# V of the neighbouring tiles subtracted behind its product, with other queues, banks and orders in an attention and feed-forward block

**Profile.** The page is one execution under the profiler, slowest core; times in us unless marked ns, Lnnn a source line. Parts: engine busy times, 40 slices in busy tenths (PEclk is TensorE's granted clock), DMA queues, the critical chain, the costliest instruction groups (busy, mean ns, idle before and its releaser), DMA issues.

```text
span 225.7 us, 4444 instructions; the slowest of 8 cores (221.1 to 225.7 us)
## 1 busy us (share of the span) xinstructions
PE 207.1 (92%) x1229; PEld 183.0 (81%) x1229; DVE 168.8 (75%) x314; ACT 150.5 (67%) x356; POOL 78.1 (35%) x80
## 2 busy tenths in 40 slices
PE   6848999899879999999988999999999997998994
PEld 3738998798779998989987798999898785786783
DVE  4099889778687787868778796877899757776544
ACT  2357778376998787887868879777778578422210
POOL 3010045233424624232453443525562603320500
PEclk9965999999999999999999999999999999999999
DMA  4899457415347462472655526372377603000002
GB/s 121 237 338 322 153 193 293 142 53 173 100 128 248 138 240 86 118 260 97 195 186 180 175 107 185 129 248 67 123 211 255 217 22 93 0 4 0 0 3 93
DMA packets 12381, 33.47 MB, mean 148 GB/s; under 512 B 1595, under 2 KB 2371, under 8 KB 12358
## 3 DMA queue, kind: packets, MB, share of 16 engines
q1 hardware_dynamic: 9232, 27.53, 36.7%
q10 hardware_dynamic: 3126, 5.66, 8.4%
HBM read 32.65 MB, written 0.54 MB: 147 GB/s over the span
## 4 chain that ended last, share of the span: by engine, by line
PE 62%; ACT 10%; issue 9%; DVE 8%; DMA 4%; POOL 4%; ACTq 1%; DVEq 0%; POOLq 0%
PE pP L327 8%; PE pP L329 7%; PE pP L328 7%; PE pY L327 6%; PE pY L328 6%; PE pY L329 6%; PE pS L392 6%; DMA xs<-x_tiles 4%; PE pAv L327 3%; PE pAv L329 3%; PE pAv L328 3%; PE pTr L416 3%; ACT pr L663 2%; ACT rB L634 2%; POOL pr L1182 1%
## 5 line engine op out<-in xcount | busy, mean ns | idle before, releaser
L1176 POOL TENSOR_SCALAR_AFFINE_SELECT pm<-pT 128x512 fp32r<-128x512 f32 x32 | 33.4, 1043 | 69.5 <-ACT pT L654 42.6
L843 DVE TENSOR_TENSOR wr<-stage,wr 128x1024 fp32r<-128x1024 f32 x44 | 54.5, 1245 | 3.9 <-ACT wr L623 3.7
L623 ACT CAST wr<-stage 128x1024 fp32r<-128x1024 f32 x44 | 46.1, 1056 | 0.4 <-issue 0.2
L327 PE MATMUL pP<-hT,wr 128*128 128x256 f32 (+1 forms) x128 | 39.2, 307 | 1.7 <-DVE hT L952 1.7
L329 PE MATMUL pP<-hT,wr 128*128 128x256 f32 (+1 forms) x128 | 38.0, 297 | 0.0
L328 PE MATMUL pP<-hT,wr 128*128 128x256 f32 (+1 forms) x128 | 38.0, 297 | 0.0
L327 PEld LDWEIGHTS pP<-hT,wr 128*128 128x128 f32 x128 | 24.9, 195 | 2.1 <-issue 2.1
L1189 POOL TENSOR_TENSOR rB<-rB,tabQ 128x512 f32<-128x512 f32 x16 | 21.0, 1314 | 14.3 <-ACT rB L634 14.2
L663 ACT ACTIVATE pr<-pS,mx 128x128 f32<-128x128 f32 x64 | 22.6, 366 | 3.8 <-DVE mx L881 3.6
L327 PE MATMUL pY<-wr,oT 128*128 128x512 f32 x60 | 23.8, 397 | 1.2 <-DVE oT L890 1.2
L328 PEld LDWEIGHTS pP<-hT,wr 128*128 128x128 f32 x128 | 25.0, 195 | 0.0
(11 more groups left out here) (224 smaller groups left out, 490.4 us busy)
## 6 DMA issues: line engine op xcount, KB each, us to landing
stage<-weight_pieces SPq DMA_DIRECT2D x44, 512.0 KB, 4.3
mod_late<-wmod_blocks ACTq DMA_DIRECT2D x16, 256.0 KB, 3.5
mod_first<-wmod_blocks SPq DMA_DIRECT2D x8, 256.0 KB, 9.7
stage<-weight_pieces SPq DMA_DIRECT2D x4, 256.0 KB, 9.9
xs<-x_tiles SPq DMA_DIRECT2D x2, 256.0 KB, 4.1
grow<-gate_rows ACTq DMA_DIRECT2D x1, 512.0 KB, 3.8
tabK<-rope_tables SPq DMA_DIRECT2D x1, 384.0 KB, 9.2
xs<-x_tiles ACTq DMA_DIRECT2D x1, 256.0 KB, 9.0
```

The costliest lines, as they stand in the source:

```text
L327: nc.tensor.matmul(o, hi_l, hi_r, start=start, stop=False, skip_group_check=True)
L623: nc.scalar.copy(wr[:, n % RING, 0, :], stage[:, n % STAGES, :]).then_inc(w_hi, 1)
L843: nc.vector.tensor_tensor(wr[:, n % RING, 1, :], stage[:, n % STAGES, :], wr[:, n % RING, 0, :], ALU.subtract).then_inc(w_lo, 1)
L1176: last = nc.gpsimd.affine_select(out=pm[:, part], in_=pT[:, part], compare_op=op, fill=0.0, base=0, pattern=[[0, G], [sign, P]], channel_m ...
```

**Old kernel.**

- median of 3 runs: 225.14 us
- profiled execution, its own time: 227.37 us
- its span, slowest core (core 0): 225.7 us
- spans of cores 0 to 7: 225.7, 221.1, 224.4, 223.3, 223.4, 223.8, 223.8, 222.6 us
- granted TensorE clock, cores 0 to 7: 0.975, 0.989, 0.977, 0.985, 0.992, 1.0, 0.992, 0.99
- PE busy, core 0: 207.1 us (92%)
- DVE busy, core 0: 168.8 us (75%)
- ACT busy, core 0: 150.5 us (67%)
- POOL busy, core 0: 78.1 us (35%)
- PE busy from 60 to 180 us, core 0: 115.90 of 120 us
- first key product (L327), core 0 and core 5: at 18.03 and 14.43 us

**Reference program.**

```python
# x [2, 1024, 512], 32 query heads, 8 key/value heads of 128, window 128
mod = (_silu(c) @ wmod).reshape(2, 6, 1, -1)
sa, ca, ga, sb, cb, gb = mod[:, 0], ..., mod[:, 5]
ga = (2 * (ga >= 0) - 1) * jnp.maximum(jnp.abs(ga), 0.25)      # gb alike
h = _layernorm(x) * (1 + ca) + sa
q, k = _rope(h @ wq), _rope(h @ wk)
v = h @ wv
scores = q k^T * 128 ** -0.5, allowed where (j <= i) & (j > i - 128)
x = x + ga * (softmax(scores) @ v) @ wo
h = _layernorm(x) * (1 + cb) + sb
x1, x2 = jnp.split(h @ w12.T + b12, 2, axis=-1)
x = x + gb * ((silu(x1) * x2) @ w3.T + b3)
```

**Change tried.**

- V of tiles 0 and 2 is projected from h itself, as V of tile 1 is. ScalarE copies V of tile 1 to `v_own` as well, and VectorE subtracts it from the other tiles' product in PSUM (`difference`), ahead of the split in high and low part. `d32` and `dT` go; V of tile 1 now comes ahead of that of tile 0 everywhere.
- All three tiles of x are asked for on the sync queue. ScalarE normalises all three; VectorE did the last. The addition of 1 to the scale goes to GpSimd. The load of the table for the exponential moves from ahead of the normalisation to behind the first block of h.
- The warm-up transposes of TensorE behind the first broadcast are 7 and not 22, with 3 more behind the transposes of tile 1 and 6 more behind those of tile 2.
- The banks of the first projections, and the order on ScalarE and VectorE around them, are others: the projection of query ("Q", 1, 0) is in bank 1, not 2; that of V of tile 1 in the first half of `pS`.
- In the last units one weight piece is split a unit later, ScalarE's normalisation of unit 14 comes behind its first split, and the gate product of the second tile comes ahead of the feed-forward scaling of the first.

```diff
-          (33, 34, 35), (36, 37, 38), (39, 40), (41, 42), (43, 44)]
+          (33, 34, 35), (36, 37, 38), (39, 40), (41,), (42, 43, 44)]
-BANK = [0, 1, 2, 3, 4, 5, 0, 1, 2] + [(j + 1) % 2 for j in range(len(FIRST_JOBS) + 1, len(JOBS) + 1)]
+DIFFERENCE = {name: v for v, name in enumerate(n for n in JOBS if n[0] == "V" and n[1] != 1)}
+BANK = [0, 1, 2, 3, 4, 5, 6, 0, 1, 0, 2] + [j % 2 for j in range(len(FIRST_JOBS) + 2, len(JOBS))]
-WARM_UP = (8, 22)
+WARM_UP = (8, 7, 3, 6)
...
-                    if t != 1:
-                        pe.wait_ge(d_done, 1)
-                    source = [hT[:, i, :, P:2 * P] if t == 1 else dT[:, i, :, t // 2, :] for i in range(2)]
+                    source = [hT[:, i, :, t * P:(t + 1) * P] for i in range(2)]
...
+                for _ in range(WARM_UP[2] if t == 1 else WARM_UP[3] if t == 2 else 0):
+                    nc.tensor.transpose(pY1[:, 0:P], ident[:], ident[:])
...
-                act.wait_ge(job_pe, JOB[name] + 1)
+                if t == 1:
+                    act.wait_ge(job_pe, JOB[name] + 1)
+                    nc.scalar.copy(v_own[:, first:first + width], bank(JOB[name])[:, 0:width])
+                else:
+                    act.wait_ge(v_diff, DIFFERENCE[name] + 1)
...
-            act.dma_start(xs[:, 1, :], xs_in[1]).then_inc(x_s[1], 16)
...
-            nc.scalar.activation(spare[:, 0:1], ones32[:, 0:1], ACT.Exp)
-            for t in range(TILES - 1):
+            for t in range(TILES):
...
+                act.wait_ge(mod_done, 2 * k + 2)
...
+                if k == 0:
+                    nc.scalar.activation(spare[:, 0:1], ones32[:, 0:1], ACT.Exp)
...
-            act.wait_ge(d_sub, 1)
-            nc.scalar.copy(dT[:, 0], d32[:]).then_inc(d_hi, 1)
...
-                if u == UNITS - 2:
-                    normalise(u)
                 split(SPLITS[u][0])
...
-                if u in ACT_NORMS and u not in SOONER:
+                if u in ACT_NORMS:
                     normalise(u)
...
+            def difference(name):
+                _, t, part = name
+                first, width = V_COLS[part]
+                dve.wait_ge(job_pe, JOB[name] + 1)
+                dve.wait_ge(v_hi, VALUE["V", 1, part] + 1)
+                o = bank(JOB[name])[:, 0:width]
+                nc.vector.tensor_tensor(o, o, v_own[:, first:first + width], ALU.subtract).then_inc(v_diff, 1)
...
             for k in range(KT):
                 first_mod(0, k)
-                if k == 0:
-                    normalise_last()
-                first_mod(1, k)
-                dve.wait_ge(mod_done, 2 * k + 1)
-                nc.vector.tensor_scalar(modc[:, CA + k:CA + k + 1], modc[:, CA + k:CA + k + 1], 1.0, None, ALU.add
-                                        ).then_inc(mod_one, 1)
                 if k:
                     h_lo(k - 1)
+                else:
+                    offset(2)
+                first_mod(1, k)
                 keys_lo(k)
             h_lo(KT - 1)
-            nc.vector.tensor_tensor(d32[:], tiles_of(h32[:])[:, :, 0::2, :], tiles_of(h32[:])[:, :, 1, :].unsqueeze(2).to_broadcast([P, KT, 2, P]),
-                                    ALU.subtract).then_inc(d_sub, 1)
...
-            dve.wait_ge(d_hi, 1)
-            nc.vector.tensor_tensor(dT[:, 1], d32[:], dT[:, 0], ALU.subtract).then_inc(d_done, 1)
...
             result_lo(15)
+            second_gate()
             second_mod(0)
             second_base()
...
-            for t in (0, 2):
+            for t in range(TILES):
                 sp.dma_start(xs[:, t, :], xs_in[t]).then_inc(x_s[t], 16)
```

More of the change, by code:

```diff
@@ L64 @@
 SPLITS = [(8, 9), (10, 11, 12), (13, 14), (15, 16), (17, 18, 19), (20, 21), (22, 23), (24, 25), (26, 27), (28, 29, 30), (31, 32),
-          (33, 34, 35), (36, 37, 38), (39, 40), (41, 42), (43, 44)]
+          (33, 34, 35), (36, 37, 38), (39, 40), (41,), (42, 43, 44)]
 FIRST_JOBS = [("K", h) for h in range(4)] + [("Q", 0, 0), ("Q", 0, 1), ("V", 1, 0), ("V", 0, 0), ("Q", 1, 0)]
-EXTRA = {0: ("V", 2, 0), 1: ("K", 4), 3: ("K", 5), 5: ("V", 0, 1), 6: ("V", 1, 1), 7: ("V", 2, 1), 9: ("K", 6), 10: ("K", 7),
+EXTRA = {0: ("V", 2, 0), 1: ("K", 4), 3: ("K", 5), 5: ("V", 1, 1), 6: ("V", 0, 1), 7: ("V", 2, 1), 9: ("K", 6), 10: ("K", 7),
          11: ("Q", 7, 1)}
-LATE_JOBS = {12: [("V", 0, 2), ("V", 1, 2)], 13: [("V", 2, 2)]}
+LATE_JOBS = {12: [("V", 1, 2), ("V", 0, 2)], 13: [("V", 2, 2)]}
 SLOT_JOBS = [([("Q", (u + 3) // 2, (u + 1) % 2)] if u < UNITS - 4 else []) + ([EXTRA[u]] if u in EXTRA else [])
@@ L207, in build @@
         pm = over("pm", "early", 0, [P, 2, G, P], F32R)
-        d32 = over("d32", "early", 24 * D, [P, KT, 2, P], F32)
-        dT = over("dT", "early", 8 * KT * P, [P, 2, KT, 2, P], F32R)
+        v_own = over("v_own", "early", 8 * KT * P, [P, NKV * DH], F32)
         xhat = over("xhat", "qT", 16 * D, [P, TILES, D], F32)
@@ L251, in build @@
         gate_tr, gate_cp, gate_out, gate_row, gate_b3 = (sem(n) for n in ("gate_tr", "gate_cp", "gate_out", "gate_row", "gate_b3"))
[L252 to L257, removed]
+        ln_stat, ln_mom, ln_var, ln_rstd, ln_off, ln_norm, ln_tr, ln_act, ln_hi, h_done = (sem(n) for n in (
+            "ln_stat", "ln_mom", "ln_var", "ln_rstd", "ln_off", "ln_norm", "ln_tr", "ln_act", "ln_hi", "h_done"))
+        job_pe, rope_swap, rope_cos, rope_sin, rope_done, v_diff, v_hi, v_done = (sem(n) for n in (
+            "job_pe", "rope_swap", "rope_cos", "rope_sin", "rope_done", "v_diff", "v_hi", "v_done"))
         (u_scores, u_halo, u_merge, u_max, u_exp, u_rsum, u_norm, u_trans, u_phi, u_plo, u_mask, u_av, u_ohi, u_olo,
@@ L281, in bank @@
         def bank(j):
-            return [pP0, pP1, pY0, pY1, pAv, pTr][BANK[j]]
+            return [pP0, pP1, pY0, pY1, pAv, pTr, pS[:, 0:512]][BANK[j]]
         def rope_b(r, rows=slice(0, P)):
@@ L301, in flat @@
             return x.rearrange("p h q -> p (h q)")
-        def tiles_of(x):
-            return x.rearrange("p k (t c) -> p k t c", c=P)
         def part_of(piece, part, lo, width):
@@ L387, in scores @@
                     pe.wait_ge(u_exp, u)
+                else:
+                    pe.wait_ge(v_done, VALUE["V", 1, 0] + 1)
                 for c in range(CHUNKS):
@@ L425, in out_proj @@
                 if g == 0:
-                    pe.wait_ge(rope_done, ROPE[(("Q", 1, 0), ("K", 3))[t]] + 1)
+                    pe.wait_ge(v_done, VALUE["V", 2, 0] + 1)
+                    pe.wait_ge(rope_done, ROPE["K", 3] + 1)
                 if u == UNITS - 1:
@@ L460, in _ @@
             for t in range(TILES):
[L461 to L464, removed]
+                pe.wait_ge(ln_norm, t + 1)
                 for k in range(KT):
@@ L722, in _ @@
             swap(("Q", 0, 1))
-            swap(("K", 2))
             split(6)
             value_hi(("V", 1, 0))
+            swap(("K", 2))
             swap(("K", 3))
@@ L932, in _ @@
             stats(1)
+            moments(1)
             offset(0)
-            moments(1)
+            variance(1)
             stats(2)
-            variance(1)
             moments(2)
+            offset(1)
             variance(2)
[L939 to L944, removed]
             def first_mod(i, k):
@@ L982, in _ @@
             split(5)
-            dve.wait_ge(d_hi, 1)
-            nc.vector.tensor_tensor(dT[:, 1], d32[:], dT[:, 0], ALU.subtract).then_inc(d_done, 1)
             cosines(("Q", 0, 0))
+            cosines(("Q", 0, 1))
             rope_add(("Q", 0, 0))
-            cosines(("Q", 0, 1))
+            split(6)
+            rope_add(("Q", 0, 1))
+            value_lo(("V", 1, 0))
             cosines(("K", 2))
-            rope_add(("Q", 0, 1))
-            split(6)
-            value_lo(("V", 1, 0))
+            difference(("V", 0, 0))
             rope_add(("K", 2))
@@ L1015, in take @@
                 if name[0] == "V":
+                    if name[1] != 1:
+                        difference(name)
                     value_lo(name)
@@ L1082, in second_norm, with second_gate, second_base @@
                     nc.vector.tensor_tensor(x1[:, t, at], x1[:, t, at], xhat2[:, t, at], ALU.add).then_inc(s_x1, 1)
-            def second_base():
+            def second_gate():
                 dve.wait_ge(u_out, LAST_OUTS[1] + 1)
                 nc.vector.tensor_tensor(x1[:, 1, :], pY[1][:], grow[:, 0, :], ALU.mult).then_inc(s_gated, 1)
+            def second_base():
                 dve.wait_ge(s_gated, GATED[1])
@@ L1205, in _ @@
                 nc.gpsimd.tensor_tensor(mv[:, t, 3:4], mv[:, t, 2:3], half[:, 0:1], ALU.pow).then_inc(ln_rstd, 1)
+            for k in range(KT):
+                pool.wait_ge(mod_done, 2 * k + 1)
+                nc.gpsimd.tensor_tensor(modc[:, CA + k:CA + k + 1], modc[:, CA + k:CA + k + 1], ones32[:, 0:1], ALU.add
+                                        ).then_inc(mod_one, 1)
             def split(n):
```

**Effect.** The kernel now needs 2.7% more time.

The change made the kernel slower: 231.26 us (median of 7 runs, 230.7 to 232.75) against 225.37 us of the kernel before in the same comparison (7 runs), a ratio of 1.0269 with a 95% interval of 1.0232 to 1.0307. The forecast was 221.7 us.

The account below looks back on a forecast made before the run. TensorE, busy 92% of the span, was taken to bound the kernel, leaving gaps in the opening and last units and the slowest core. Sum: 225.1 - 2.0 - 1.2 + 0.3 - 0.5 = 221.7 us, range 219.7 to 224.2.

Parts of the forecast that it names:

- six subtractions and three copies: In the units: subtractions behind products (0.4 to 0.7 us each) and copies fall mostly where VectorE has free time, costing nothing.
- x on one queue: Opening: all x on the sync queue starts core 0 some 3 us sooner; worth 2.0 us until another core sets the time.
- Bank and lighter opening: Opening: query 1 gets a bank free long before, and VectorE and ScalarE work goes out; counted 1.2 us.
- Half clock in the keys: Key projection: fewer warm-up transposes may leave products at 0.32 instead of 0.17 us; 0.3 us taken back.
- The end: Last units: the gate product of 0.69 us leaves the path ahead of the 0.9 us wait for xhat; 0.5 us gained.
- The rival in the prediction: Table load and low clock hold keys back 3 us while V's banks stall units: about 226.5 us; chance of slower 0.05.

Follow-up runs that it names:

- second traces: Changed kernel and kernel before, both unmodified, each traced again on one chip: 230.28 us (4 runs), ratio 1.0194, and 226.86 us (1 run).

**Why the prediction was wrong.**

**The main cause.** The kernel went from 225.37 to 231.26 us because the subtraction of V, 0.43 us long, stands in the middle of a chain in unit 13. ScalarE handles the V product of tile 2 ahead of the exponentials of that unit. Before, it could do so as soon as TensorE was done. Now it waits for VectorE's subtraction, which comes behind the row maxima, two low parts and a weight split. ScalarE stood 4.4 us, the exponentials were late, and TensorE waited 3.91 us for the bank of the scores. With nothing but the exponentials of unit 13 moved ahead of that part of V, the changed kernel took 225.92 us, 0.9985 of the kernel before and not 1.0269. With the subtraction alone put in the kernel before, it took 232.36 us (1.0247), with the same wait of 3.90 us.

**The step that failed** is the one that priced the six subtractions and three copies at nothing, "mostly in units where VectorE has a fifth of its time free". The durations were right (0.43 to 0.70 us) and so was the free share: VectorE's busy time went from 168.8 to 170.1 us, between the two slowest cores' pages. A share of free time says nothing of an operation that two engines hand to each other three times (TensorE's product, VectorE's difference, ScalarE's high part, VectorE's low part) when each takes it in its place in a fixed order. The six of them made ScalarE wait 11.7 us on core 0. I should have laid the new wait into ScalarE's list for each unit that has a V job, and looked for what stands behind it: in unit 13 it is the exponentials. In the other units a query or V of tile 1 is the first job and the exponentials stand ahead of the subtracted V; there TensorE shows no wait of that size, but the step from unit 8 to unit 9, behind the subtraction listed in unit 7, is longer too, 10.7 us on every core against 9.5 to 10.1.

**Units 13 to 15 in full.** This part of the span grew from 13.5 to 19.6 us on cores 0 and 1, by 6.1 (18.4 to 19.9 us over all cores of two traces). With the exponentials first it is 15.7 to 16.5 us, so some 2.4 us stay. About half of that is in the step from 13 to 14 (8.3 us, not 7.1). There the row maxima come 1.6 us later than before (core 0), in the main behind a weight piece that ScalarE rounded late, after 1.76 us of waiting for the subtraction of unit 12. The other half is in the step from 14 to 15 (7.7 us in the mean, not 6.5), where ScalarE waits 2.6 to 3.3 us for the write of the split bias, which it issues behind V. Both chains are read from traces, and neither was taken away in a run.

The clock has a small part. Behind the 3.91 us wait the granted clock was 0.50 (1.2 GHz) for up to 5 us. The step from 14 to 15 took 8.1 us in the mean of the changed kernel's cores and 7.7 us with the exponentials first, where the clock stayed full, so the half clock cost some 0.4 us at most. The Trainium skill, page "TensorE: Matmul & The Clock Gate", section "What's actually happening", says that the throttled state is the default and that activity releases it; the trace agrees, with 1.00 before the wait and 0.50 behind it.

**The opening: gained, by another term than the first one counted, and mostly lost again by unit 13.** I took 2.0 us for x on one queue and 1.2 us for the bank of query 1 with the work that leaves the opening, and gave 0.3 back for the clock, 2.9 in sum. Each kernel was traced twice. The first scores moved from 42.2 and 41.8 to 40.3 and 39.3 us in the mean of the cores, by 2.2; the latest core of the second traces moved from 44.3 to 40.3.

- *x on one queue, 2.0 us: not shown.* The first key product starts 1.3 us sooner (13.9 and not 15.2 us, means over two traces). But the kernel before with only the subtraction of V changed, and x still on two queues, has its first scores at 40.2 us, and at 39.4 with the exponentials of unit 13 moved too, as early as the changed kernel. I also took the late start as a trait of core 0; core 2 had it too (44.3 us), and in the second trace it was core 3.
- *Bank and lighter opening, 1.2 us: right in kind, too small.* The same kernel with the subtraction alone shows a wait for that bank of 0.2 to 0.6 us instead of 0.6 to 2.8, with the bank as it was: the work on the difference of h that left VectorE's list made most of that wait, and it is 3.5 us on core 0 (1.22 and 2.31 us), not the 2.6 that I took. The 2.2 us are there without any new bank. In the changed kernel, putting the old banks back cost 0.6%, 1.2 to 1.4 us, with a wait of 1.6 us.
- *Half clock in the keys, 0.3 us back: it came out the other way.* Between 10 and 25 us, 5 and 6 of the 8 cores of the kernel before had a lowered clock, and 2 of 8 in each trace of the changed kernel.

By the scores of unit 13 little of it is left: they start at 164.2 us before and 163.6 after (second traces, means). The step from 8 to 9 took back 1.1 us of the 2.5. So the sum was wrong in taking a gain of the opening as a gain of the whole, with the subtractions free in the units behind it.

**The end: right, undersized.** I counted 0.5 us for the gate product; from the scores of unit 15 to the end it is 42.2 to 42.4 us instead of 44.3, so 1.9 us. With the subtraction alone it stayed at 44.1 to 44.3, so the gain is of the orders in the last units. Which of them makes it was not run alone.

**The rival in the prediction.** It saw a slower kernel at 226.5 us, through the load of the exponential's table and the low clock in the keys and through banks of V. The direction came true by another way: the keys were not held back, and the long wait is for the exponentials of unit 13.

**The clock of 0.81** was no part of the prediction. It was seen in both traces of the changed kernel, at different times and on different cores, and in none of the other six traces. Where it lasted longest it cost 3 to 4 us: units 0 to 13 took 127.5 us on cores 6 and 7 of the first trace and 123.8 to 124.8 on the others, and the end 46.2 instead of 42.3 us on cores 4 and 5 of the second. The slowest core of the second trace got 1.8 us longer by it. A low clock on two cores is no trait of the change alone: in an untraced execution of the kernel before, cores 2 and 3 had a mean granted clock of 0.86 and took 236.5 and 234.7 us, the other six 219.8 to 225.3. What sets it off stays open. The Trainium skill, page "TensorE: Matmul & The Clock Gate", section "Seeing it yourself", tells of a peak-current limit at 13/16 of the clock (0.81) that takes a whole die; the level agrees, but in the second trace cores 4 and 5 had 0.81 while 6 and 7 of the same die had 1.00.

**The sum as it came out**, by the second traces, means of the eight cores: opening -2.5, units 0 to 13 +1.9, units 13 to 15 +5.7, end -1.0 (-2.0 but for the two cores with 0.81), together +4.1 us, beside 4.4 us in the measured times of the same comparison (ratio 1.0194). With the exponentials of unit 13 first it is -2.8, +2.1, +2.4 and -1.8, together nothing, as measured (0.9985, interval 0.9944 to 1.0025). So even with the long wait gone the units lose what the opening and the end gain, and the kernel is no faster than before.

**What to carry to other kernels.**

When an operation is moved from ahead of a product to behind it, its price is not its duration but the place of the handover in each engine's fixed order: write down, for each unit, what stands behind the new wait on the engine that waits, and whether that work frees a buffer which TensorE needs. Where it does, put the work that frees the buffer first; here one swapped order was worth 1.7 to 2.8% of the time. A free share of a fifth on an engine is no room for something that another engine waits for. And a gain at the start counts only as far as it is still there at the end: read the start of a late stage before and after, not only that of the first.

**What was not expected of the hardware.**

- The clock of 0.81 in long stretches, up to the 42 us from 184 to 226 us, on two cores of a die while the other two have 1.00.
- A wait of 2.5 us in the kernel before was followed by a stretch at a mean clock of 0.66 on core 3, so a gap of that size can cost clock beside its own length. It doesn't always: core 6 of the same trace waited 2.5 us at the same place and kept 1.00.
- The last of the three tiles of x (256 KB each) landed 4.0 to 9.0 us after its request over the 16 cores of the two traces with one tile on the scalar queue, and 3.2 to 6.0 us after it with all three on the sync queue.
